# Token layers of a fused kernel: phase by phase, or as a pipeline over eight jobs

## The diff under test

The two layers and four batch elements become eight jobs, number 4 l + b. In each of eleven steps every engine works on up to four jobs: the keys, queries and values of job `step`; context and attention output of job `step - 1`; feed-forward of job `step - 2`; and, for the last layer, the head of job `step - 3`. The phases themselves are unchanged, as functions of layer and batch element. The buffers for key exponents, hidden values and the product of context and output weights are laid out by batch element, and the layernorm ahead of the next stage goes to the buffer `z` instead of `y`. That stage's turning and projections are also interleaved by batch element, on TensorE with `turn_first(b + 1)` ahead of the projections of `b`. The numbers by which engines wait for a layernorm follow its new turn (`LN_TURN`). No matmul, activation or vector operation is added or taken away.

```diff
+JOBS = L * B
+LN_TURN = {(0, b): b + 1 for b in range(B)}
+for step in range(1, JOBS + 4):
+    for back, n in ((2, 2), (1, 1), (3, 0)):
+        l, b = divmod(step - back, B)
+        if 0 <= step - back < JOBS and (n or l == L - 1):
+            LN_TURN[2 * l + n if n else 5, b] = len(LN_TURN) + 1
...
-        expkT = big[:, 0:4096].rearrange("p (c t) -> p c t", c=NC4)
+        expkT = big[:, 0:4096].rearrange("p (b c t) -> p b c t", b=B, c=NC4)
...
-        gmat = big[:, 0:2048].rearrange("p (b c d) -> p b c d", b=B, c=NC4)
+        gmat = expkT.rearrange("p b c t -> p b (c t)")[:, :, 0:NC4 * D].rearrange("p b (c d) -> p b c d", c=NC4)
...
-        hid_v = q_v.rearrange("p t c -> p (t c)").rearrange("p (c t) -> p c t", c=NC4)
+        hid_v = q_v.rearrange("p t c -> p (t c)").rearrange("p (b c t) -> p b c t", b=B, c=NC4)
...
+        def jobs_at(step, *backs):
+
+            return [divmod(step - back, B) if 0 <= step - back < JOBS else None for back in backs]
...
@@ TensorE: each phase is now a function of (layer, batch element); the order is @@
+            for step in range(JOBS + 3):
+                now, last, second, third = jobs_at(step, 0, 1, 2, 3)
+                if second:
+                    turn_tokens(2 * second[0] + 1, second[1])
+                if last:
+                    turn_keys(*last)
+                if now:
+                    turn_tokens(2 * now[0], now[1])
+                if third and third[0] == L - 1:
+                    turn_tokens(2 * L, third[1])
+                if second:
+                    hidden_tokens(*second)
+                if last:
+                    token_context(*last)
+                    turn_queries(*last)
+                if now:
+                    token_keys(*now)
+                if last:
+                    context_weights(*last)
+                if second:
+                    second_tokens(*second)
+                if last:
+                    token_outputs(*last)
+                if third and third[0] == L - 1:
+                    token_heads(third[1])
+                if now:
+                    token_queries_values(*now)
...
@@ ScalarE @@
+            def token_queries_values(l, b):
+                for t in (2 * b, 2 * b + 1):
+                    ps = take(("v", l, t))
+                    act.activation(v_v[:, t, :], ps[:, :], ACT.Copy).then_inc(act_evac, 1)
+                    act.wait_ge(dve_evac, free_at[("q", l, t)])
+                    act.activation(q_v[:, t, :], q_v[:, t, :], ACT.Exp).then_inc(q_exp, 1)
...
+            for step in range(JOBS + 3):
+                now, last, second, third = jobs_at(step, 0, 1, 2, 3)
+                if second:
+                    l, b = second
+                    gain_shift(2 * l + 1, b, V_G2 + l, V_B2 + l)
+                if last:
+                    keep_turned_keys(*last)
+                if now:
+                    l, b = now
+                    gain_shift(2 * l, b, V_G1 + l, V_B1 + l)
+                if third and third[0] == L - 1:
+                    gain_shift(2 * L, third[1], V_GF, V_BF)
+                if second:
+                    hidden_tokens(*second)
+                if last:
+                    keep_turned_queries(*last)
+                if now:
+                    token_keys(*now)
+                    token_queries_values(*now)
...
-            evac96(5)
-            queries(5, HD ** -0.5)
+            evac96(5, batches=[0])
+            for b in range(B):
+                if b < B - 1:
+                    evac96(5, batches=[b + 1])
+                queries(5, HD ** -0.5, [b])
...
@@ VectorE @@
+            for step in range(JOBS + 3):
+                now, last, second, third = jobs_at(step, 0, 1, 2, 3)
+                if last:
+                    keep_context(*last)
+                if now:
+                    largest_keys(*now)
+                if last:
+                    keep_context_weights(*last)
+                if second:
+                    l, b = second
+                    add_to_x(("f2", l, b), b, R_FF2 + D * l)
+                if last:
+                    l, b = last
+                    add_to_x(("o", l, b), b, R_OUT + D * l)
+                if second:
+                    l, b = second
+                    ln_apply_at(LN_TURN[2 * l + 2, b], x, y_v, pair(b), 128)
+                if last:
+                    l, b = last
+                    ln_apply_at(LN_TURN[2 * l + 1, b], x, y_v, pair(b), 128)
+                if third and third[0] == L - 1:
+                    if third[1] == 0:
+                        dve.wait_ge(ld_head, 16 * (1 + B))
+                        for s in range(2):
+                            for p in range(2):
+                                dve.wait_ge(st_y[s][p], 16)
+                    token_heads(third[1])
+                if now:
+                    l, b = now
+                    exponents_of_queries(l, 2 * b)
+                    exponents_of_queries(l, 2 * b + 1)
+                    finish_q(l, 2 * b)
+                    finish_q(l, 2 * b + 1)
+                if third and third[0] == L - 1:
+                    b = third[1]
+                    ln_apply_at(LN_TURN[5, b], h, z, range(NT * b, NT * b + NT), CP)
+
             def three(b):
...
@@ GpSimd @@
-            for n in range(2 * L + 1):
-                if n == 1:
-                    pool.memset(ctxT, 0.0).then_inc(ctx_zeroed, 1)
-                for b in range(B):
-                    power(B * n + b, range(2 * b, 2 * b + 2), 128)
-            
+            for b in range(B):
+                power(b, range(2 * b, 2 * b + 2), 128)
+            pool.memset(ctxT, 0.0).then_inc(ctx_zeroed, 1)
+            for step in range(1, JOBS + 3):
+                last, second, third = jobs_at(step, 1, 2, 3)
+                if second:
+                    l, b = second
+                    power(LN_TURN[2 * l + 2, b] - 1, range(2 * b, 2 * b + 2), 128)
+                if last:
+                    l, b = last
+                    power(LN_TURN[2 * l + 1, b] - 1, range(2 * b, 2 * b + 2), 128)
+                if third and third[0] == L - 1:
+                    b = third[1]
+                    power(LN_TURN[5, b] - 1, range(NT * b, NT * b + NT), CP)
```

More of the change, by code:

```diff
@@ L427, in _, with turn_tokens @@
                 done(mm, "dve")
-            def turn_tokens(n):
-                for b in range(B):
-                    pe.wait_ge(ln_y, B * n + b + 1)
-                    ps = claim(("yT", n, b), "act")
-                    for i in range(2):
[L435 to L453, removed]
+            def turn_tokens(n, b):
+                pe.wait_ge(ln_y, LN_TURN[n, b])
+                ps = claim(("yT", n, b), "act")
+                for i in range(2):
+                    mm = pe.transpose(ps[:, 128 * i:128 * i + 128], y_v[:, 2 * b + i, :], ident[:, :])
+                done(mm, "act")
@@ new lines, in token_keys @@
+            def token_keys(l, b):
+                pe.wait_ge(act_evac, free_at[("yT", 2 * l, b)])
+                pe.wait_ge(ld_layer[l], 64)
+                for p in range(2):
+                    ps = claim(("k", l, b, p), "dve", "act")
+                    for i in range(2):
+                        c = 2 * p + i
+                        mm = pe.matmul(ps[:, NI * i:NI * i + NI],
+                                       wqkv[l][:, INNER + 128 * c:INNER + 128 * c + 128],
+                                       yT_v[:, NI * b:NI * b + NI], start=True, stop=True)
+                    done(mm, "dve")
@@ L459, in _, with turn_keys @@
                                    start=True, stop=True), "act")
-                for t in range(VT):
-                    pe.wait_ge(act_evac, free_at[("k", l, t // 2, 1)])
-                    ps = claim(("kt", l, t), "act")
+            def turn_keys(l, b):
+                pe.wait_ge(act_evac, free_at[("k", l, b, 1)])
+                for i in range(2):
+                    ps = claim(("kt", l, 2 * b + i), "act")
                     for c in range(NC4):
-                        mm = pe.transpose(ps[:, 128 * c:128 * c + 128], expkT[:, c, 128 * t:128 * t + 128],
+                        mm = pe.transpose(ps[:, 128 * c:128 * c + 128], expkT[:, b, c, 128 * i:128 * i + 128],
@@ L466, in _ @@
                                           ident[:, :])
                     done(mm, "act")
[L469 to L477, removed]
@@ L479, in _, with token_context @@
-                for t in range(VT):
+            def token_context(l, b):
+                pe.wait_ge(act_evac, free_at[("kt", l, 2 * b + 1)])
+                pe.wait_ge(act_evac, free_at[("v", l, 2 * b + 1)])
+                ps = claim(("ctx", l, b), "dve")
+                for c in range(NC4):
+                    for i in range(2):
+                        t = 2 * b + i
+                        mm = pe.matmul(ps[:, 128 * c:128 * c + 128], v_v[:, t, 128 * c:128 * c + 128],
+                                       expk[:, t, 128 * c:128 * c + 128], start=(i == 0), stop=(i == 1))
```

(158 more changed lines are left out.)

58 lines of the change are left out of this document (4 added, 54 removed).

## What the kernel has to compute

```python
x = einsum('bchpwq,dcpq->bhwd', patches, conv_w) + conv_b      # 4 x 256 x 128
for i in range(2):
    y = ln(x, ln1_g[i], ln1_b[i])
    q, k, v = split(y @ qkv_w[i], 3)                           # 8 heads of 64
    q = softmax(q, axis=-1) * 64 ** -0.5                       # over the 64 channels of a head
    k = softmax(k, axis=-2)                                    # over the 256 tokens
    ctx = einsum('bhnd,bhne->bhde', k, v)
    x = x + einsum('bhnd,bhde->bhne', q, ctx) @ out_w[i] + out_b[i]
    y = ln(x, ln2_g[i], ln2_b[i])
    x = x + gelu(y @ ff1_w[i] + ff1_b[i]) @ ff2_w[i] + ff2_b[i]
h = ln(x, lnf_g, lnf_b) @ head_w + head_b                      # 4 x 256 x 192
```

## The kernel as it stood

| | before |
|---|---|
| median of 3 runs | 1018.26 us (1017.01 to 1026.1) |
| the profiled execution | 1019.76 us, span 1017.9 us |
| PE (TensorE matmul) busy | 902.7 us, 89% of the span |
| PEld (weight load) busy | 737.4 us, 72% |
| DVE (VectorE) busy | 525.3 us, 52% |
| ACT (ScalarE) busy | 424.5 us, 42% |
| POOL (GpSimd) busy | 258.3 us, 25% |
| chain that ended last, by engine | PE 79%, DVE 14%, issue 2%, DMA 2% |

### Profiler output for the unedited kernel

How to read it: one execution, slowest core, us unless ns; L and a number is a source line. 1 busy time by engine, 2 the same in 40 slices (tenths; PEclk the granted TensorE clock), 3 DMA queues, 4 the chain that set the end, 5 groups by cost and what they waited for, 6 DMA issues and landing times.

```text
span 1017.9 us, 20936 instructions
## 1 busy us (share of the span) xinstructions
PE 902.7 (89%) x7268; PEld 737.4 (72%) x7269; DVE 525.3 (52%) x1676; ACT 424.5 (42%) x1148; POOL 258.3 (25%) x392
## 2 busy tenths in 40 slices
PE   7699899779999999999699999982999986975996
PEld 3359759657888888888476666582999984765995
DVE  0396486574444645545336666567344337464333
ACT  0153563412554454535025666520444543422552
POOL 1100100152332332322023333210454412003431
PEclk9899898969999999999699999985899997986997
DMA  9800000020000000000000000039111119042113
GB/s 348 275 1 1 1 0 1 1 94 1 1 2 2 2 2 2 2 3 2 1 1 1 2 1 2 2 78 280 39 46 43 43 55 223 3 167 84 45 36 86
DMA packets 28061, 50.27 MB, mean 49 GB/s; under 512 B 4477, under 2 KB 21805, under 8 KB 27085
## 3 DMA queue, kind: packets, MB, share of 16 engines
q1 hardware_dynamic: 23756, 40.55, 13.6%
q0 software_dynamic: 4224, 8.66, 2.6%
HBM read 41.13 MB, written 8.06 MB: 48 GB/s over the span
## 4 chain that ended last, share of the span: by engine, by line
PE 79%; DVE 14%; issue 2%; DMA 2%; ACT 1%; POOL 0%; SPq 0%; ACTq 0%; DVEq 0%; POOLq 0%
PE bank L590 11%; PE bank L839 8%; PE bank L599 7%; PE bank L672 6%; PE bank L802 6%; PE bank L608 4%; PE bank L682 3%; PE bank L558 3%; PE bank L812 3%; PE bank L415 2%; PE bank L698 2%; DVE st L1217 2%; PE bank L475 2%; PE bank L513 2%; PE bank L449 2%
## 5 line engine op out<-in xcount | busy, mean ns | idle before, releaser
L590 PE MATMUL bank<-low,qg 96*120 96x288 f32 x464 | 133.4, 410 | 0.5 <-DVE low L1338 0.5
L1805 POOL TENSOR_TENSOR rstd<-ve,mhalf 96x3 f32<-96x3 f32 (+1 forms) x44 | 35.2, 800 | 306.4 <-DVE ve L1223 306.4
L1841 POOL TENSOR_TENSOR qg<-low,wlT 96x240 f32<-96x240 f32 x116 | 68.8, 595 | 163.1 <-PE bank L590 143.8
L1383 DVE TENSOR_REDUCE nm<-bank 120x1 f32<-120x288 f32 x116 | 53.1, 458 | 109.7 <-PE bank L590 108.2
L1051 ACT ACTIVATE pt<-bank,nm 120x288 f32<-120x288 f32 x116 | 58.0, 500 | 108.6 <-DVE nm L1383 108.1
L599 PEld LDWEIGHTS bank<-wms,pt 121*96 121x96 f32 x696 | 85.0, 163 | 16.5 <-issue 0.6
L599 PE MATMUL bank<-wms,pt 121*96 121x120 f32 x696 | 90.1, 266 | 0.4 <-ACT big L1062 0.4
L590 PEld LDWEIGHTS bank<-low,qg 96*120 96x120 f32 x464 | 76.8, 184 | 17.9 <-issue 1.8
L839 PE MATMUL bank<-low,big 128*128 x504 | 87.5, 329 | 0.7 <-ACT big L1137 0.7
L839 PEld LDWEIGHTS bank<-low,big 128*128 128x128 f32 x504 | 81.6, 190 | 3.7 <-issue 3.4
L672 PE MATMUL bank<-low,qg 96*126 96x288 f32 x224 | 75.9, 421 | 0.9 <-DVE low L1338 0.9
(11 more groups left out here) (244 smaller groups left out, 1661.2 us busy)
## 6 DMA issues: line engine op xcount, KB each, us to landing
low<-in_ew SPq DMA_DIRECT2D x16, 579.0 KB, 7.2
big<-in_patches SPq DMA_DIRECT2D x7, 1024.0 KB, 13.6
big<-in_ew SPq DMA_DIRECT2D x4, 1152.0 KB, 13.5
big<-in_ew SPq DMA_DIRECT2D x4, 768.0 KB, 20.0
tokens<-y SPq DMA_DIRECT2D x3, 864.0 KB, 18.0
z<-results SPq DMA_DIRECT2D x8, 216.0 KB, 3.7
low<-in_qkv_w SPq DMA_DIRECT2D x2, 768.0 KB, 10.1
big<-in_ew SPq DMA_DIRECT2D x4, 384.0 KB, 11.8
```

The source lines that it names most:

```text
L590: mm = pe.matmul(bank[v % 3][0:MR, 0:N], qg[v % 4][0:r, k, :], kT[0:r, k, N * b:N * b + N], start=(k == 0), stop=(k == CK - 1))
L1383: dve.tensor_reduce(nm[v % 4][0:MR, :], bank[v % 3][0:MR, 0:N], AX.X, ALU.max, negate=True)\
L1841: pool.tensor_tensor(qg[u][0:CP, :, :].rearrange("p k (h n) -> p k h n", h=H), qT[0:CP, :, n0:n0 + RT].unsqueeze(2).to_broadcast([CP, CK, ...
```

## Expected

A loop through ScalarE's order, 18.8 us a step, was taken as the bound, not TensorE's 16.5 us of work. The token stage summed to 176 us against 173.0; 1018.26 + 3, less about 1, gave 1020 us, range 1007 to 1029.

## Timing with the edit

Change in run time: +0.9%.

| | before | after |
|---|---|---|
| median | 1017.01 us (17 runs, 1013.02 to 1026.1) | 1027.38 us (17 runs, 1022.76 to 1034.72) |
| ratio to before | | 1.009, 95% interval 1.0068 to 1.0111 |
| profiled execution, span | 1019.76 us, 1017.9 us | 1027.38 us, 1025.5 us |
| PE / DVE / ACT / POOL busy | 902.7 / 525.3 / 424.5 / 258.3 us | 899.0 / 529.2 / 438.1 / 258.8 us |

What follows compares the result with a forecast made beforehand.

Steps and rivals of the forecast that it cites:

- No change within 1%, 1020 us in a range of 1007 to 1029: Whole kernel: gaps filled in the middle are given back at both ends, giving 1020 us; chance of within 1% 0.68.
- the sum: Token stage added up from its parts after 43.9 us: 176 us against 173.0 before, so 3 more, less about 1.
- The gaps are filled in the middle: Token stage: TensorE's idle gaps, some 24 us to win, are filled in the full steps and given back at both ends.
- The loop through ScalarE: Each token step: feed-forward gain and shift stands behind the previous step's last query exponent; 18.8 us a step against 19.9.
- TensorE's 16.5 us of work: Token steps: not the bound; if steps came down to it, near 1004 us; chance of faster by over 1% 0.17.
- 113 + 2.5: Token stage: six full steps at 113 us, and the heads' additions on VectorE at 2.5 us.
- The first steps at 25.3 us and 0.6 for the evacuation: Token stage's start: first transposes 1.8 us, steps 0 and 1 23.5 us; the evacuation opening the loop 0.6 us.
- The last steps and the handover at about 35 us: Token stage's end: drain of steps 8 to 10 24 us, then heads, power and GpSimd's memsets 11.5 us.
- Less about 1 us for matmuls that run faster with shorter gaps: TensorE's matmuls: shorter gaps make them run faster, taking about 1 us off the kernel's time.
- A table load pair in each step: ScalarE in each token step: gains a Gelu load, then an Exp load, 1.28 us each.
- The handover behind GpSimd's fills: Token stage's end: GpSimd's memsets come after heads and power, together 11.5 us.

## Looking back

### Why the prediction was right, and where it was off

**The main cause of the 9 us.** The pipeline was given an order on ScalarE in which the gain and shift of the feed-forward input stands behind the exponent of the previous step's last query tile. That exponent hangs on the attention output of the same step, by way of VectorE. This closes a loop of 18.2 us around each step, in which TensorE has 15.8 us of work, and so the overlap wins next to nothing over the old 19.9 us for each job. With only those exponents moved behind the gain and shift, the kernel took 1003.98 us, 0.9824 of the kernel before instead of 1.009 of it, and a step fell to 16.2 us. TensorE's matmuls took as long in the token stage as before (147.2 us at a mean clock of 0.89); its idle time grew from 25.8 to 35.1 us. The loop's wait, 16.9 us, stands where the old kernel had 17.8 us of waits for layernorms, and the last steps with the handover hold 15.1 us of idle time, 8.3 of them for GpSimd's fills, where the old handover held 6.9.

**No change within 1%, 1020 us in a range of 1007 to 1029: held, but at the edge.** The measured ratio of 1.009 (1.0068 to 1.0111) is about 9 us slower, where the sum said 2. The token stage alone became 9.2 us longer, where 3 had been forecast; the next stage's projections gave 2.5 us back.

**"The gaps are filled in the middle": they were not.** TensorE idled for 8.7 of the 79.6 us of an old layer and for 15.0 of the 116.2 us of the six full steps. The forecast's own terms said so: 16.5 us of work in a step of 18.8 leaves as much idle time as before. The steps that are shorter than 19.9 us are so by their clock.

**The loop through ScalarE sets the step, not TensorE's 16.5 us of work: right.** The forecast of 18.8 us met 18.2 us in steps at the full clock and 19.8 in those with a lower one. Six full steps and the first heads came to 116.2 us, where 113 + 2.5 had been forecast. That closeness is in part luck: at 18.2 us each, the six and the heads would have come to some 111 us (an estimate: 6 x 18.17 and 2.2), and three steps at a lower clock added some 5. One link of the sum was wrong: the context weights were said to wait for the key exponents of the present step, and the attention outputs for them (10.4 us into the loop). They wait for the exponents of the step before, which were long done; TensorE came to the attention outputs straight from the second feed-forward matmul, 9.5 us into the loop, and VectorE's second addition began at 11.6 instead of 12.2. That is the 0.6 us between 18.8 and 18.2.

**The first steps at 25.3 us and 0.6 for the evacuation: nearly.** They took 27.1 us, 1.2 more.

**The last steps and the handover at about 35 us: the term that was mis-sized.** They took 39.0 us. The mechanism was right: one batch element, nothing to hide its two layernorms, and GpSimd's fills behind the last power. The durations had been taken from rows at the full clock. TensorE's clock in this stretch was 0.72 on average. Two feed-forward groups took 3.78 and 3.34 us where the same group takes 1.99 at the full clock, and the last heads took 2.40 us where an earlier group took 1.28. These three groups alone make 4.3 us. The kernel without the token layers' Gelu happened to run the same stretch at the full clock up to its last head: its 120 matmuls were busy for 18.1 us instead of 23.8, and the stretch took 34.7 us, close to the forecast's 35.

**"Less about 1 us for matmuls that run faster with shorter gaps": right in sign, but not for its reason.** In the token stage nothing was won. The clock was higher in the six full steps (0.95, against 0.90 and 0.91 in the old layers) and low in the longer last stretch (0.72), and the matmuls took 147.2 us before and after. In three of the six full steps it fell to 0.91; the two of them without the heads took 1.65 us more than their neighbours. The next stage's projections did run faster, 27.84 us busy instead of 30.32. Whether their new order by batch element brought that was not tried alone.

**A table load pair in each step: there, and free.** ScalarE's busy time grew by 13.6 us with ten more loads. In the full steps they fall between evacuations that nobody awaits. With the Gelu of the token layers left out, and its loads with it, the kernel took 1027.6 us, 1.0059 of before (1.0022 to 1.0097), and the wait in the steps stayed (17.0 us in all, 16.9 with the Gelu). The Trainium skill, "ScalarE: Activation LUTs", section "What ACT_TABLE_LOAD costs", gives 1283 ns for the load and about 1380 ns of draining beside it. The trace has 1283 ns for the load, but the activation behind one starts at 110.00 us when the one ahead of it ends at 108.68. The measurement decides: 1.3 us a switch.

**The handover behind GpSimd's fills: right.** With the fills moved ahead of the last two powers, as they had stood ahead of all four in the old order, the kernel took 1021.6 us, 1.0024 of before (0.9975 to 1.0072), TensorE's wait for the fills fell from 8.3 to 2.3 us, and the next stage's first transposes started 6.5 us earlier. The interval touches that of the changed kernel, so the trace carries this reading. With both orders mended the kernel took 999.93 us, 0.9768 of before.

**What stays open.** 1.6 us of the 9 are not in the two profiled executions. The layout of the buffers by batch element was not tried alone. Every order tried here has it, the ones that are faster than the old kernel too, so it is not what makes the changed kernel slower than they are; what it costs or gives by itself is not known. Nor was the new order of the next stage's projections tried alone. Why the clock fell in some steps and not in others with the same wait of 2.23 us was not settled.

### What to carry to other kernels

A pipeline over engines has the period of its longest loop, not of its busiest engine. For each engine, go from the first instruction of a step back to the one just ahead of it in program order, and ask what that one waits for. If it hangs on the end of the same step, the step is serial, however the jobs overlap. Here moving two activations by a few places shortened the span by 23.8 us (1.009 to 0.9824 of the old time), where the change without it had cost 9.

When work that was hidden under a phase (fills, constants) is left at the end of a pipeline, it comes to stand alone. Put it ahead of the last small operations that only the last job needs.

Price the last steps of a pipeline at both clocks. With about the same idle time (15.1 and 16.6 us), this stretch took 39.0 us at a mean clock of 0.72 in one kernel, and 34.7 us in another, whose clock was 1.00 up to the last head.

### What the runs showed of the hardware that was not expected

**TensorE's clock made the waits dearer.** The waits of 2.2 to 3.5 us ahead of the first feed-forward matmuls summed to 16.6 us, and without them the next stage started 22.0 us earlier: 13.8 us of that is idle time, and 8.2 us is the same matmuls at a higher clock (0.94 on average instead of 0.89). The granted clock was 0.95 over the six full steps, in each of which the engine had idled for 2.2 us, and 1.00 over 119 us once it didn't. Between the levels of 1.2 and 2.4 GHz, the same eight matmuls of the first feed-forward layer took 1.99 us in the best step and 3.78 in the worst. The length of the wait right ahead of them did not decide it: behind 3.5 us they took 3.78 us in the changed kernel and 1.99 in the one without the Gelu.

**A small operation of VectorE stood still beside one of GpSimd.** VectorE makes 96 x 128 numbers of bf16 from a constant. In the changed kernel that takes as long as the addition on GpSimd that started 0.14 us ahead of it:

```profile
226.04 5.05 POOL L1920 TENSOR_TENSOR h<-h,row 96x2304 f32<-96x2304 f32 x1
...
226.18 5.00 DVE L1445 TENSOR_SCALAR lanes<-consts 96x128 bf16<-96x128 f32 x1 [1.13 <-POOL iota L1916]
```

With the fills moved ahead, the same operation starts before the addition and takes 0.22 us. The next two, on 128 x 26 elements each, run into the addition and take 5.19 us together, where they took 0.36 in the changed kernel:

```profile
225.48 0.22 DVE L1445 TENSOR_SCALAR lanes<-consts 96x128 bf16<-96x128 f32 x1
225.62 5.19 DVE L1448 TENSOR_SCALAR spare_row<-spare_row,vec 128x26 f32<-128x26 f32 x2
225.71 5.07 POOL L1921 TENSOR_TENSOR h<-h,row 96x2304 f32<-96x2304 f32 x1 [1.14 <-DVE z L1305]
```

In the kernel before, too, these two took 5.18 us beside the same addition. So too the last layernorm's three applies: 3.70 us together beside the fills, and 0.95 us where the fills had been done. The Trainium skill, "SBUF — State Buffer", section "Who interferes with whom", says that VectorE's two-port modes, which `tensor_scalar` can enter, and GpSimd lock the same pair of ports for a whole instruction, so that the later one stands still. By that rule, the trace agrees: 5.00 and 0.22 us for one and the same operation. In the changed kernel this cost nothing that TensorE waited for, and with the fills moved it gave back 1.8 us.
